# Projections and attention of a neighborhood-attention layer in one block, with the first value strips loaded during the projections

**Profile.** How to read it: one execution, slowest core, us unless ns; L and a number is a source line. 1 busy time by engine, 2 the same in 40 slices (tenths; PEclk the granted TensorE clock), 3 DMA queues, 4 the chain that set the end, 5 groups by cost and what they waited for, 6 DMA issues and landing times. The chain is left out here.

```text
span 409.0 us, 17486 instructions
## 1 busy us (share of the span) xinstructions
PE 385.4 (94%) x6815; PEld 317.1 (78%) x6815; DVE 283.8 (69%) x1289; ACT 284.2 (69%) x687; POOL 182.3 (45%) x292
## 2 busy tenths in 40 slices
PE   4799998699999999999988999999999989999996
PEld 3566665688989898888865887888878865499996
DVE  2753235479999999999985687686776999702334
ACT  3546566478888888888857667767667567577664
POOL 9595542445555565655274432523424386200000
PEclk9899999899999999999998999999999999999999
DMA  7975554777565656666500011010010129001234
GB/s 214 290 188 173 173 184 146 200 173 169 130 163 135 161 139 161 139 151 147 119 2 3 26 40 37 26 53 26 26 51 26 53 55 406 5 0 51 104 116 141
DMA packets 81090, 47.06 MB, mean 115 GB/s; under 512 B 22096, under 2 KB 76816, under 8 KB 80800
## 3 DMA queue, kind: packets, MB, share of 16 engines
q1 hardware_dynamic: 77952, 45.44, 40.2%
q0 software_dynamic: 1408, 0.71, 1.1%
q10 hardware_dynamic: 1696, 0.53, 0.6%
HBM read 29.34 MB, written 17.08 MB: 114 GB/s over the span
## 5 line engine op out<-in xcount | busy, mean ns | idle before, releaser
L259 ACT ACTIVATE x_place<-x_place 128x140 f32<-128x140 f32 x256 | 84.2, 400 | 19.4 <-DVE x_place L250 17.8
L250 DVE CUSTOM_DVE_ANT_0 x_place<-ps_s,bias_tab 128x140 f32<-128x140 f32 x256 | 59.5, 298 | 3.7 <-PE ps_s L239 3.7
L929 POOL TENSOR_SCALAR states<-states 128x512 f32<-128x512 f32 x15 | 22.4, 1494 | 65.1 <-ACT states L1272 65.1
L894 POOL COPY probs_rest<-x_place 128x80 f32<-128x80 f32 x64 | 16.4, 256 | 61.5 <-ACT x_place L259 61.5
L239 PE MATMUL ps_s<-k_now,q_now 32*32 32x140 f32 x2112 | 36.8, 290 | 0.0
L984 PE MATMUL ps_key<-ident,x_place 128*124 128x128 f32 x256 | 33.9, 276 | 1.1 <-PEq L344 1.1
L1013 PE MATMUL ps_o<-v_rest,rest_t 80*32 80x132 f32 x512 | 28.9, 288 | 4.7 <-issue 3.8
L1019 PE MATMUL ps_o<-v_main,main_t 124*32 124x33 f32 x2048 | 31.1, 197 | 0.0
L1019 PEld LDWEIGHTS ps_o<-v_main,main_t 124*32 124x32 f32 x2048 | 31.1, 112 | 0.0
L270 POOL COPY k_now<-key_place 128x700 f32<-128x700 f32 x32 | 24.6, 768 | 13.4 <-POOLq L344 13.4
L984 PEld LDWEIGHTS ps_key<-ident,x_place 128*124 128x124 f32 x256 | 29.4, 141 | 1.3 <-issue 1.2
(11 more groups left out here) (215 smaller groups left out, 1104.4 us busy)
## 6 DMA issues: line engine op xcount, KB each, us to landing
v_main<-v_windows SPq DMA_DIRECT2D x32, 528.0 KB, 4.0
v_windows<-value_place SPq DMA_DIRECT2D x32, 132.0 KB
res<-in_x SPq DMA_DIRECT2D x16, 256.0 KB, 5.4
t_map<-res SPq DMA_DIRECT2D x16, 256.0 KB, 2.3
chunked<-t_map SPq DMA_DIRECT2D x2, 2048.0 KB, 9.5
out<-res SPq DMA_DIRECT2D x7, 512.0 KB, 2.7
v_windows<-value_place SPq DMA_DIRECT2D x32, 99.0 KB
v_rest<-v_windows SPq DMA_DIRECT2D x128, 16.5 KB, 3.3
```

Source lines behind the costliest of these rows:

```text
L250: nc.vector.tensor_tensor_reduce(out=probs[:, n % 2, g, h, :], in0=ps_s[h][:, g * KEYS:(g + 1) * KEYS], in1=bias_tab[:, rows, g, h, :], sc ...
L259: last = nc.scalar.activation(probs[:, n % 2, g, h, :], probs[:, n % 2, g, h, :], ACT.Exp, bias=negmax[:, n % 2, g, h:h + 1], scale=-1.0)
L929: nc.gpsimd.tensor_scalar(expo[:, s, 0, :], expo[:, s, 0, :], 1.0, None, ALU.min)\
```

**Old kernel.**

| | before |
|---|---|
| median of 3 runs | 409.67 us |
| the profiled execution | 410.82 us |
| its span | 409.0 us |
| mean granted TensorE clock | 0.987 |
| TensorE matmuls busy | 385.4 us (94%) |
| VectorE busy | 283.8 us (69%) |
| ScalarE busy | 284.2 us (69%) |
| GpSimd busy | 182.3 us (45%) |

**Reference program.**

```python
x = x + _L0_conv_ref(_gn(x), w_qkv, b_qkv, rpb, w_proj, b_proj)
# _L0_conv_ref:
qkv = (x @ w_qkv + b_qkv).reshape(B, H, W, 3, NH, HD)
q = qkv[..., 0, :, :] * SCALE
k, v = qkv[..., 1, :, :], qkv[..., 2, :, :]
k_nb = k[:, idx_h][:, :, :, idx_w]      # the 7 x 7 neighbours of each position
v_nb = v[:, idx_h][:, :, :, idx_w]
attn = softmax(einsum('bhwnd,bhpwqnd->bnhwpq', q, k_nb) + bias, over p and q)
out = einsum('bnhwpq,bhpwqnd->bhwnd', attn, v_nb) @ w_proj + b_proj
# then layer 1 on the tokens:
t = t + _L1_attn_ref(_ln_t(t), W, b)
t = t + _L1_ffn_ref(_ln_t(t), W, V, gamma, beta)
```

**Modification.**

- The first block is gone: its work is now at the head of each engine's program in the second block (`load_sync`, `load_gpsimd`, `load_tensor`, `load_scalar`, `load_vector`), and single waits stand where the end of the block stood.
- `x_b`, the turned second image, lives on, and `v_main`, `rest_t`, `o_n` and `o_t` are laid over its columns; `probs_rest` lies in `x_place`. The attention uses the PSUM banks of the projections.
- The values of strips 0 and 1 are loaded during the projections, after the stores of groups 11 and 12; the last three stores come later.
- The last group's values are made ahead of its queries and keys.
- Three PSUM banks instead of two take the turned groups. Only 13 groups are turned ahead of the projections, the other three between the first projections. The last group of the first image is turned twice, and VectorE measures it in PSUM.
- Products of zeros run on TensorE ahead of the first turn and after each of the first eight.
- The scales of the first image are made earlier in the order, those of the second later. GpSimd issues the loads of the weights and biases later in its program.

The diff, with lines that are only re-indented left as context:

```diff
+AFTER = PROBS + 4 * NH
+probs_rest = x_place[:, AFTER:AFTER + 4 * NH * REST].rearrange("p (n g k) -> p n g k", n=2, g=2)
+x_b = sb("x_b", [128, T])
+MAINS, RESTS, OUTS = VS * NB * VC, 4 * 128, 4 * C
+v_main = x_b[:, 0:MAINS].rearrange("p (s j c) -> p s j c", s=VS, j=NB)
+rest_t = x_b[0:NH * REST, MAINS:MAINS + RESTS].rearrange("p (n g q) -> p n g q", n=2, g=2)
+o_n = x_b[:, MAINS + RESTS:MAINS + RESTS + OUTS].rearrange("p (n g c) -> p n g c", n=2, g=2)
+o_t = x_b[:, MAINS + RESTS + OUTS:MAINS + RESTS + OUTS + 2 * QR * W].rearrange("p (n q) -> p n q", n=2)
+v_in = [sem(f"v_in{i}") for i in range(VS)]
+weighed = sem("weighed")
+gathered = sem("gathered")
...
+def load_values(sp, n):
...
+FIRST_STORES = NG - 3
...
-    x_b = sb("x_b", [128, T])
...
-    ps_t, ps_g = ps_s[0:2], ps_s[2]
-    ps_q = pb("ps_q", [128, G])
-    ps_k = pb("ps_k", [128, G])
-    ps_v = [pb(f"ps_v{i}", [128, TG, C]) for i in range(2)]
+    ps_t, ps_g = (ps_s[0], ps_s[1], ps_s[3]), ps_s[2]
+    EARLY = NG - 3
+    pr_q = pb("pr_q", [128, G])
+    pr_k = pb("pr_k", [128, G])
+    pr_v = [pb(f"pr_v{i}", [128, TG, C]) for i in range(2)]
...
+    def load_sync(sp):
         sp.dma_start(ident[:], identity).then_inc(ident_in, 16)
...
-            for g in range(NG - 2):
+        sp.sem_inc(v_in[1], BIASED)
+        for g in range(FIRST_STORES):
             sp.wait_ge(v_out, g + 1)
             store_values(sp, g)
+            if g >= FIRST_STORES - VS:
-        @block.gpsimd
-        def _(pool):
+                n = g - (FIRST_STORES - VS)
+                if n == 0:
+                    sp.wait_ge(v_border_set, 16 * 4 * B)
+                    sp.wait_ge(v_cleared, 1)
+                    for i in range(VT):
+                        sp.wait_ge(v_stored[0][i], 64 * (GB // VT))
+                sp.wait_ge(v_mm, GB + 3 + 2 * n)
+                load_values(sp, n)
+    def load_gpsimd(pool):
         nc.gpsimd.memset(zeros[:], 0.0).then_inc(zero_set, 1)
-            pool.dma_start(wqkv[:], w_qkv).then_inc(weights_in, 16)
-            pool.dma_start(gm[:], group_mean).then_inc(weights_in, 16)
-            pool.dma_start(bqk[:, 0:1], column(b_qkv[0:C])).then_inc(weights_in, 16)
-            pool.dma_start(bqk[:, 1:2], column(b_qkv[C:2 * C])).then_inc(weights_in, 16)
-            pool.dma_start(bv[:], row(b_qkv[2 * C:3 * C]).partition_broadcast(128)).then_inc(weights_in, 16)
-            pool.dma_start(bp[:], row(b_proj).partition_broadcast(128)).then_inc(bp_in, 16)
+        pool.dma_start(gm[:], group_mean).then_inc(mean_in, 16)
...
+        pool.dma_start(wqkv[:], w_qkv).then_inc(weights_in, 16)
...
+        pool.dma_start(bqk[:, 0:1], column(b_qkv[0:C])).then_inc(bv_in, 16)
+        pool.dma_start(bqk[:, 1:2], column(b_qkv[C:2 * C])).then_inc(bv_in, 16)
+        pool.dma_start(bv[:], row(b_qkv[2 * C:3 * C]).partition_broadcast(128)).then_inc(bv_in, 16)
+        pool.dma_start(bp[:], row(b_proj).partition_broadcast(128)).then_inc(bp_in, 16)
...
+        pool.sem_inc(gathered, 2)
+        for g in range(2):
+            gather(pool, 0, g)
+    def load_tensor(pe):
         def turn(g):
             pe.wait_ge(x_in[g], 16)
-                if g >= 2:
-                    pe.wait_ge(xt_ready, g - 1)
-                to = ps_t[g % 2][:].rearrange("p (i n) -> p n i", i=TG)
+            if g >= 3:
+                pe.wait_ge(xt_ready, g - 2)
+            if g == GB - 1:
+                turn_to(g, pr_q).then_inc(turned_twice, 1)
+            turn_to(g, ps_t[g % 3]).then_inc(transposed, 1)
+        def turn_to(g, bank):
+            to = bank[:].rearrange("p (i n) -> p n i", i=TG)
             for i in range(TG):
...
                                            res[:, g * TG + i, :], ident[:])
-                last.then_inc(transposed, 1)
+            return last
...
+        def project_values(g):
+            if g >= 2:
+                pe.wait_ge(v_out, g - 1)
+            for i in range(TG):
+                last = nc.tensor.matmul(pr_v[g % 2][:, i, :], x_cols(g)[:, i * 128:(i + 1) * 128],
+                                        wn[:, g // GB, 2 * C:3 * C], start=True, stop=True)
+            last.then_inc(v_mm, 1)
         def project(g):
-                b, s = g // GB, g % 2
+            b = g // GB
             if g % GB == 0:
...
             cols = x_cols(g)
+            if g == NG - 1:
+                project_values(g)
             if g > 0:
                 pe.wait_ge(q_out, g)
...
+            nc.tensor.matmul(in_order(pr_k), wn[:, b, C:2 * C], cols, start=True, stop=True).then_inc(qk_mm, 1)
+            if g < NG - 1:
+                project_values(g)
...
+        def idle_product(n):
+            nc.tensor.matmul(ps_g[:, 0:n], zeros[:, 0:128], zeros[:, 0:n], start=True, stop=True)
+        for i in range(3):
+            idle_product(384)
         pe.wait_ge(ident_in, 16)
-            for g in range(NG):
+        for g in range(EARLY):
             turn(g)
-                if g == GB + 3:
+            if g < GB:
+                idle_product(128)
+            if g == GB + 2:
                 average(0)
...
             project(g)
+            if EARLY + g < NG:
+                turn(EARLY + g)
             if g == NG - 5 or g == NG - 3:
...
                 score(pe, (g - NG + 5) // 2 - 1, (g - NG + 7) // 2 % 2)
-                if g == 1:
+            if g == 4:
                 average(1)
-                if g == 5:
+            if g == 6:
                 shift_biases(1)
...
+        for g in range(EARLY):
+            if g == GB + 3:
                 root(0)
...
         for g in range(NG):
-                if g == 4:
+            if g == 6:
                 root(1)
...
+            if EARLY + g < NG:
+                copy_x(EARLY + g)
...
+            if g == GB - 1:
+                dve.wait_ge(turned_twice, 1)
+                nc.vector.bn_stats(gstats[:, g, :], pr_q[:]).then_inc(gn_stats, 1)
+            else:
...
         moments_of(0)
-            for g in range(GB, GB + 3):
-                statistics(g)
+        statistics(GB)
         scales(0)
-            for g in range(GB + 3, NG):
+        for g in range(GB + 1, EARLY):
             statistics(g)
         biases(0)
-            moments_of(1)
         dve.wait_ge(ones_set, 1)
...
             values(g)
-                if g == 2:
-                    scales(1)
+            if EARLY + g < NG:
+                statistics(EARLY + g)
+            if EARLY + g == NG - 1:
+                moments_of(1)
             if g == 5:
+                scales(1)
+            if g == 6:
                 biases(1)
...
+    ps_key = pr_v
+    ps_turn = pr_q[:].rearrange("p (t c) -> p t c", c=128)
+    ps_o = pr_k
...
+        load_gpsimd(pool)
         pool.wait_ge(bp_in, 16)
         for n in range(STRIPS):
+            if n < 2:
+                pool.wait_ge(k_out, (n + 1) * GB)
+                pool.wait_ge(q_out, (n + 1) * GB)
             if n + 2 < STRIPS:
...
                 place_keys(n + 2)
-            gather(n, 0)
+            if n > 0:
+                gather(pool, n, 0)
...
+        load_tensor(pe)
+        pe.wait_ge(v_out, NG)
         turn_main(0, 0)
         for n in range(1, 2):
+            pe.wait_ge(q_out, NG)
             turn_rest(n, n % 2)
             score(pe, n, n % 2)
+            pe.wait_ge(k_out, NG)
             weigh(n, n % 2)
...
+        load_scalar(act)
+        act.wait_ge(v_border_set, 16 * 4 * B)
...
+        load_sync(sp)
+        for g in (NG - 3, NG - 2):
+            sp.wait_ge(v_out, g + 1)
+            store_values(sp, g)
+        for n in range(VS, STRIPS):
+            if n == SB:
                 for s in range(VT):
-                    sp.wait_ge(v_stored[n // SB][s], 64 * (GB // VT))
-            load_values(n)
-            if n < 2:
-                store_values(sp, NG - 2 + n)
+                    sp.wait_ge(v_stored[1][s], 64 * (GB // VT))
+            load_values(sp, n)
+            if n == VS:
+                sp.wait_ge(v_out, NG)
+                store_values(sp, NG - 1)
...
+        load_vector(dve)
+        dve.wait_ge(v_border_set, 16 * 4 * B)
+        dve.wait_ge(k_out, NG)
+        dve.wait_ge(qk_mm, 2 * NG)
+        dve.wait_ge(v_mm, NG)
+        nc.vector.memset(o_t[:], 0.0).then_inc(o_cleared, 1)
```

More of the change, by code:

```diff
@@ L270, in place_keys, with gather @@
                 nc.gpsimd.tensor_copy(k_now[:, n % 2], k_map[:, b, r:r + KR, :]).then_inc(k_placed, 1)
+            def gather(pool, n, g):
+                pool.wait_ge(exponentiated[g], n + 2)
+                last = nc.gpsimd.tensor_copy(probs_rest[:, n % 2, g, :].rearrange("p (h k) -> p h k", h=NH),
+                                             probs[:, n % 2, g, :, FIRST:KEYS])
+                if g == 1:
+                    last.then_inc(gathered, 1)
+            def load_values(sp, n):
+                b, r, s = n // SB, n % SB, n % VS
+                if n >= VS:
+                    sp.wait_ge(weighed, n - VS + 1)
+                win = v_windows[b, 1, r * QR, :]
```

(89 more changed lines are left out.)

495 lines of the change are left out of this document (216 added, 279 removed).

**Predicted.** TensorE was taken to bound the kernel before and after, except at the end of the first block. The sum was 409.7 - 5.5 (seam) - 1.0 (start) = 403.2 us, with a range of 400.4 to 407.0 us.

**After the run.** New time over old: 0.9883, so faster.

The kernel takes 404.48 us (median of 4 runs, 404.06 to 405.67) against 408.97 us before (4 runs, 407.91 to 410.98). The ratio is 0.9883, with a 95% interval of 0.9848 to 0.9919, so about 1.2% faster. The profiled execution took 404.06 us with a span of 402.3 us; the span before was 409.0 us. These two spans differ by 6.7 us, more than the medians: up to the last set of scores the difference is 5.4 us (199.52 against 194.09 us), and the rest comes in the stages behind the attention, which the change doesn't touch (before, the clock stood at its lower level, 1.2 GHz, from 221.85 to 225.26 us; in this execution it did not).

What follows compares the result with a forecast made beforehand.

Steps and rivals of the forecast that it cites:

- The direction: Whole kernel: chances 0.80 for faster by over 1%, 0.14 for within 1%, 0.06 for slower by over 1%.
- The term of the start: Ahead of the first projection: it starts 1.5 to 2.5 us earlier, less turns done later; 1.0 us taken as gain.
- The later turns: Three groups of turns moved behind the first projection's start cost TensorE about 1.7 us in a stretch where it is full.
- The idle products: Products of zeros at the start cost nothing, as they run while TensorE waits for input.
- The term of the seam: From projections to attention: block end and long interval together give 5.5 us of a possible 5.8 us.
- where the block's end was: After the last projection: strip 0's turns follow at once, so the scores of strip 2 come about 1.6 us earlier.
- the long interval: The 8.42 us from strip 2's scores to the next strip's shrink towards the steady interval, by up to 4.2 us.
- the rest of the kernel is shifted unchanged: Behind the start and the seam: everything keeps its length and only comes earlier.
- The prediction's way to the other side: Early loads of values hold up the last stores in the same queue; VectorE waits, projections and second image's strips starve: 414 us.
- are only requested once the second block is open: Seam: the first values are requested late, with 3.06 us of TensorE idleness before the first product with values at 75.23 us.

**Why the prediction held, and where its steps missed.**

A strip is four rows of the image in the attention, and the seam is the passage from the projections to the attention; the lead is how much earlier than before the scores of a strip start. The gain, 409.0 us to 404.5 us, has two causes. At the seam TensorE no longer stands still for 1.05 us at the end of the first block and then for 3.06 us ahead of the first products with values. At the start, the first projection no longer waits for the last of 16 input groups and for scales that were ready only at 19.96 us. In the trace the lead is 2.2 us at strip 1, all from the start, and 5.4 us at strip 8, so the seam adds 3.1 us; the medians show 4.5 us in all, with an interval of about 3.3 to 6.2 us.

Runs that put parts back agree. With the block's end and the late loads of values put back and only the new start kept, the kernel took 407.4 us, 0.53% or 2.2 us less than before, and from strip 1 to strip 8 it took 39.49 us, against 39.60 us before and 36.47 us with the change. But the parts don't simply add. With all groups turned first again and the new seam kept, strip 1 came 2.0 us later and strip 8 only 0.8 us later, as both kernels then wait for the same values.

- The direction, the time and the range: 403.2 us was forecast, with 400.4 to 407.0 us, and 404.5 us was measured. The two terms of the sum were both mis-sized, in opposite directions, and part of the agreement is luck.
- The term of the start was 1.0 us and measured 2.2 us. The prediction said that three groups of turns leave the stretch ahead of the first projection, that the scales come earlier in the order and that the input doesn't share with the weights, and put the first projection 1.5 to 2.5 us earlier; it came 3.41 us earlier. The first two causes were right, and each is needed: with all groups turned first again the first projection was back at 21.24 us, though the scales were ready at 17.62 us; in the kernel before the scales came at 19.96 us, so that later turns alone would have gained about 0.6 us, an estimate that puts the projection 0.83 us behind the scales, as in the run with the old order of the loads, where they came last. What was mis-sized is the price of the turns: the prediction counted their own time, 1.12 us for two groups, while TensorE, which takes its work in order, stood behind the landing of the last group at 19.92 us, where now the thirteenth, at 16.73 us, is enough. The old order of the weight loads took back 1.0 us, of which 0.6 us lie within the spread of the other kernels.
- The later turns were to take back 1.7 us; from the first projection to the scores of strip 1 the lead fell from 3.41 to 2.23 us, by 1.2 us.
- The idle products were said to cost nothing. That is so; without them the first projection came at 18.10 us, inside the spread, so they bring nothing either.
- The term of the seam was 5.5 us and measured 3.1 us. Up to strip 3 the prediction's mechanism worked as said: the lead rose from 2.23 us at strip 1 to 7.65 us at strip 3, which is 5.4 us (2.1 us where the block's end was, 1.6 us forecast; 3.3 us in the long interval, up to 4.2 us forecast). Not all of the long interval was the wait: behind the 3.06 us the clock stood at 1.2 GHz, and the turns took 1.72 us instead of 1.04 us. The step that failed is the one behind it, that the rest of the kernel is shifted unchanged. By strip 6 2.3 us were given back.
- The give-back has two causes. 1.25 us of it went from strip 5 to strip 6. The last three stores, 2.4 us of issuing each, stood ahead of the loads of strips 2 and 3 in one queue; strip 3's values landed at 84.24 us, and the products with them had waited for 1.16 us. Strip 2's values, at 78.85 us, made TensorE wait 0.78 us, but the kernel before waited 0.77 us for its own. The prediction's way to the other side named this queue with the wrong order: there the early loads were to hold the stores. Another 1.0 us went from strip 3 to strip 4, which was not foreseen: TensorE stood still for 0.76 us in the middle of products without a wait, and went on 1.3 us after a transfer of 16,384 bytes on the instruction queue. That this is code being fetched is argued, not shown. When the stores were moved behind the loads, strip 3's values no longer held TensorE, but it stood still for 1.85 us in that other way and the clock fell; the kernel took 407.0 us, a ratio of 0.9938 to before, where the change has 0.9883.
- That the first strips' values "are only requested once the second block is open" was true, but the early request is not what counts. With one block and the loads late again, the first values came 2.6 us later and the scores of strip 8 only 0.35 us later, measured from strip 1. Removing the block end alone brings 2.7 us at the seam, the early loads alone 2.1 us, both 3.0 us, in one execution of each kernel.

What stays open is what would be left without the transfers on the instruction queue: no run took them away. At strip 2 the two causes coincide, as the values landed at 78.85 us and such a transfer ended at 77.55 us, which with the 1.3 us of the others gives the same 78.9 us; at strip 3 they don't, as the last such transfer had ended at 81.84 us, 2.5 us ahead of the products.

**What to carry to other kernels.**

An engine that works in order waits at the first instruction whose input is late; before a stage can start early, look for work of a later kind that stands ahead of it in the program, here the turns of the last three input groups, and move that behind. Look at every condition of that stage: here the scales had to come earlier as well, or only about 0.6 us (an estimate) of the 3.4 us would have been won. When a wait at a seam is removed, follow the lead strip by strip until the steady state: what the faster engine gains has to be kept against every queue that served it with the old slack, and 5.4 us won at the seam shrank to 3.1 us in three strips. Two cures of the same wait don't add (2.7 and 2.1 us gave 3.0 us), so each should be tried without the other.

**What was not expected of the hardware.**

- TensorE stood still for 0.28 to 2.25 us without a wait that the profile shows, in seven of the ten profiled kernels, each time until 1.26 to 1.45 us after a transfer of 16,384 bytes on the instruction queue (of the longest, 0.9 us is ScalarE's, whose exponentials for those turns ended at 70.79 us). The transfers come on the first pass through the attention's loop and not while it repeats, so that the price of new code is the likely reading; no run isolated it. In the kernel before, TensorE went on 1.19 and 1.38 us after such transfers too, at 75.23 and 85.59 us, but values had landed 0.09 us ahead of both.
- A standstill can be paid twice. Behind the 3.06 us without products ahead of 75.23 us in the kernel before, the granted clock was 1.2 GHz instead of 2.4 GHz from 75.07 to 78.49 us. With the stores behind the loads, after 1.85 us ahead of 75.85 us, it was so from 76.09 to 79.50 us, and with two stores issued by GpSimd, in a standstill of 2.25 us, it fell at 71.38 us and stayed low for 6.83 us. Eight turns then took 1.72 to 1.97 us instead of 1.04 us. The kernel after, whose longest standstill there was 1.16 us, kept 2.4 GHz there, and so did the one with the block's end put back, with 1.43 us.
- Without the idle products the clock was at its upper level from 8.72 us on as well, though it had fallen from 13.63 to 17.05 us in the kernel before; what made the difference there was not isolated.
